# A four-stage attention pipeline on one core: the tables that place its instructions are replaced, and a hardware loop over three batches is written out

**Trace summary.** One profiled execution on the slowest core, in us unless ns is written; L12 is line 12 of the kernel. 1 busy time (PEld: TensorE's weight loads), 2 busy tenths in 40 slices (PEclk: granted clock), 3 DMA queues, 4 the chain that ended last, 5 costly groups with the idle time before them and its releaser, 6 DMA issues.

```text
span 1706.9 us, 21368 instructions
## 1 busy us (share of the span) xinstructions
PE 1478.4 (87%) x6666; PEld 718.6 (42%) x6666; DVE 1045.4 (61%) x1920; ACT 821.1 (48%) x1530; POOL 266.4 (16%) x305
## 2 busy tenths in 40 slices
PE   7679789999989998998999988999888898865982
PEld 5436445443544445443544454444433353322330
DVE  4543385877568665858386846876685656463501
ACT  1123202566447652766266634665276527642671
POOL 6003112101220113010400122012201130100000
PEclk9889767999999999999999999999999998885996
DMA  2000022002310322030401131032203120321001
GB/s 55 13 13 7 7 50 50 13 14 50 64 25 1 75 40 43 7 75 3 82 7 39 38 63 28 2 75 33 44 1 75 26 47 5 75 33 31 15 12 38
DMA packets 31574, 58.71 MB, mean 34 GB/s; under 512 B 14679, under 2 KB 16863, under 8 KB 31457
## 3 DMA queue, kind: packets, MB, share of 16 engines
q1 hardware_dynamic: 26272, 48.31, 12.8%
q0 software_dynamic: 4160, 6.83, 2.8%
q10 hardware_dynamic: 1024, 2.10, 0.8%
HBM read 14.37 MB, written 4.50 MB: 11 GB/s over the span
## 4 chain that ended last, share of the span: by engine, by line
PE 52%; DVE 11%; SPq 11%; DMA 9%; issue 8%; ACT 8%; POOL 1%; DVEq 0%; ACTq 0%; POOLq 0%
PE ps L1456 52%; DVE mx L1401 7%; SPq L798 4%; ACT p L1130 4%; SPq L795 4%; DMA inverse_sums<-inv 3%; DMA qp<-q3h 3%; SPq L771 2%; DMA invw<-inverse_sums 1%; DMA acc<-inverse_sums 1%; DMA kp<-k3l 1%; DVE mx L1397 1%; ACT hn L1038 1%; ACT vt L1110 1%; ACT L1130 1%
## 5 line engine op out<-in xcount | busy, mean ns | idle before, releaser
L1401 DVE TENSOR_REDUCE mx<-ps 128x1 f32<-128x512 f32 x1024 | 629.2, 682 | 122.3 <-PE ps L1456 119.8
L1130 ACT ACTIVATE p<-ps 128x512 f32<-128x512 f32 x1024 | 543.9, 603 | 314.9 <-PE ps L1456 314.1
L1456 PE MATMUL ps<-kp,qp 63*128 63x512 f32 x1024 | 347.2, 482 | 57.7 <-DMA kp<-k3l 23.2
L1456 PE MATMUL ps<-qp,kp 64*128 64x512 f32 x1024 | 362.4, 469 | 23.3 <-ACT p L1130 22.3
L1456 PE MATMUL ps<-p,vt 128*32 128x512 f32 x2048 | 290.9, 627 | 25.0 <-ACT p L1130 22.9
L1456 PEld LDWEIGHTS ps<-qp,kp 64*128 64x128 f32 x1024 | 151.5, 189 | 333.6 <-ACT p L1130 258.9
L1456 PEld LDWEIGHTS ps<-kp,qp 63*128 63x128 f32 x1024 | 161.2, 198 | 152.9 <-DVE mx L1401 65.2
L1090 ACT ACTIVATE p<-ps 128x512 f32<-128x512 f32 x128 | 76.4, 598 | 246.3 <-PE ps L1456 239.8
L955 POOL TENSOR_TENSOR acc<-acc,p 128x512 f32<-128x512 f32 x96 | 122.7, 1278 | 113.1 <-ACT p L1090 106.7
L1456 PE MATMUL ps<-p,vT 128*128 128x512 f32 x256 | 123.6, 604 | 0.4 <-DVE inv L1434 0.3
L1397 DVE TENSOR_REDUCE mx<-ps 128x1 f32<-128x512 f32 x128 | 81.7, 684 | 36.4 <-PE ps L1456 36.4
(11 more groups left out here) (196 smaller groups left out, 1587.0 us busy)
## 6 DMA issues: line engine op xcount, KB each, us to landing
qp<-q3h SPq DMA_DIRECT2D x128, 64.0 KB, 3.7
xin<-in_x SPq DMA_DIRECT2D x8, 512.0 KB, 4.4
acc<-inverse_sums SPq DMA_DIRECT2D x16, 256.0 KB, 3.5
kp<-k3h POOLq DMA_DIRECT2D x64, 64.0 KB, 4.7
x3a<-x SPq DMA_DIRECT2D x8, 512.0 KB, 5.8
kp<-k3h SPq DMA_DIRECT2D x64, 64.0 KB, 3.0
x3b<-x3a SPq DMA_DIRECT2D x8, 512.0 KB, 3.4
ogc<-og SPq DMA_DIRECT2D x64, 64.0 KB, 2.4
```

Source lines behind the costliest of these rows:

```text
L1130: a.activation(p3[:, s % 2, i, :], ps[:, SB + (u + 1) % 3, :], ACT.Exp).then_inc(sem("p3_ready"), 1)
L1401: v.tensor_reduce(mx3[:, i, c, h:h + 1], ps[:, bank, :], AX.X, ALU.max).then_inc(sem("mx3_ready"), 1)
L1456: return nc.tensor.matmul(o, l, r, start=start, stop=stop)
```

**Starting point.**

- time, median of 3: 1703.62 us
- the profiled execution: 1708.7 us, span 1706.9 us
- mean granted TensorE clock: 0.918 of full speed
- PE (TensorE matmul) busy: 1478.4 us, 87%
- DVE (VectorE) busy: 1045.4 us, 61%
- ACT (ScalarE) busy: 821.1 us, 48%
- POOL (GpSimd) busy: 266.4 us, 16%
- chain that ended last: PE 52%, DVE 11%, SyncE's DMA queue 11%, DMA 9%, issue 8%, ACT 8%

**Task.**

```python
# L0: non-local block, keys and values max-pooled 2x2 (256 of them), 64 inner channels
theta = conv1x1(x, w_theta); phi = maxpool2(conv1x1(x, w_phi)); g = maxpool2(conv1x1(x, w_g))
x = bn(conv1x1(softmax(theta.T @ phi) @ g, w_W)) + x
# L1: Haar transform to 16x16, 1x1 fusion, spatial attention (7x7), channel attention, projection, inverse Haar
x = haar_idwt(relu(bn(conv1x1(ch_map * spatial, proj_w)))) + x
# L2: group norm, one-head attention over 1024 positions, 128 channels
h = group_norm(x, 16 groups); q, k, v = conv1x1(h, wq), conv1x1(h, wk), conv1x1(h, wv)
x = x + conv1x1(v @ softmax(q.T @ k * C ** -0.5).T, wp)
# L3: group norm, eight-head attention (16 channels each) over 1024 positions, then norm, MLP with gelu
q, k, v = split(conv1x1(group_norm(x, 32 groups), w_qkv))
x = x + conv1x1(heads(v @ softmax(q.T @ k * temp).T), w_out)
x = x + mlp(group_norm(x, 32 groups))
```

**Change tried.** All numbers of the three tables are replaced, and LAST no longer repeats STEADY. The loop over windows 2 to 4 is replaced by the same windows written one after the other, so every wait in them is on a constant. No instruction that computes is added or removed. The strings of `tiles` have 225 or 156 digits; here they are told by the laps of their first and last tile.

```diff
 FIRST = {
-    "scores2": (79, 81, 81, 82, 88, ...
-    "tiles": run 0 in laps 63 to 72, run 1 in 128 to 155, run 2 in 157 to 214
-    "packed": (2, 159), "packed_k": 147
+    "scores2": (79, 79, 79, 79, 80, ...
+    "tiles": run 0 in laps 44 to 57, run 1 in 129 to 155, run 2 in 168 to 222
+    "packed": (5, 136), "packed_k": 152
...
-            "L1.1": {0: 63, 2: 63, 4: 63, 8: 72, 10: 74, 13: 75, 15: 76},
+            "L1.1": {0: 43, 2: 43, 4: 49, 8: 54, 10: 54, 13: 63, 15: 63},
...
 STEADY = {
-    "inv2": (16, 19), "spread2": (16, 23), "out2": (12, 40)
-    "tiles": run 0 in laps 3 to 67, run 1 in 58 to 90, run 2 in 94 to 148
-    "packed": (3, 86), "packed_k": 87, "moved": (85, 116)
+    "inv2": (10, 25), "spread2": (24, 49), "out2": (17, 41)
+    "tiles": run 0 in laps 3 to 69, run 1 in 81 to 93, run 2 in 91 to 148
+    "packed": (0, 112), "packed_k": 85, "moved": (109, 123)
...
-            "HN": {0: 7, 2: 7, 3: 7},
+            "HN": {0: 3, 2: 3, 3: 4},
...
 LAST = {
-    "tiles": run 0 in laps 3 to 67 (as STEADY: "000413000440002020312000000010222011...")
-    "packed": (3, 86), "packed_k": 87
+    "tiles": run 0 in laps 2 to 75 ("001010000000000010011111210111202102...")
+    "packed": (2, 80), "packed_k": 72
...
         "PE": {
-            "TL": {0: 12, 2: 12, 5: 16, 7: 21, 9: 23, 11: 75, 13: 75},
+            "TL": {0: 43, 2: 43, 5: 49, 7: 55, 9: 63, 11: 81, 13: 81},
         "DVE": {
-            "TL": {1: 12, 3: 12, 4: 15, 6: 15, 8: 21, 12: 71, 14: 73},
+            "TL": {1: 43, 3: 44, 4: 45, 6: 49, 8: 55, 12: 80, 14: 80},
         "SP": {
-            "HN": {0: 7, 2: 7, 3: 7},
+            "HN": {0: 5, 2: 5, 3: 24},
...
     start()
-    window(Batch(-1))
-    for b in range(0, 2):
-        window(Batch(b))
-    with eng.Fori(2, B - 3) as b:
-        window(Batch(b))
-    for b in range(B - 3, B + 1):
+    for b in range(-1, B + 1):
         window(Batch(b))
```

More of the change, by code:

```diff
@@ L43 @@
     "late": (0, 225),
[L44 to L58, removed]
@@ L59 @@
-    "turned": {"DVE": (75, 164, 224), "PE": (74, 172, 224), "ACT": (76, 162, 222), "SP": (83, 174, 224)},
-    "moved": (63, 215),
+    "scores2": (79, 79, 79, 79, 80, 84, 84, 87, 88, 89, 91, 95, 98, 104, 109, 109),
+    "values2": (81, 81, 82, 82, 85, 85, 94, 94, 104, 105, 107, 109, 109, 112, 112, 113),
+    "copy2": (91, 110),
+    "den2": (102, 115),
+    "inv2": (87, 129),
+    "spread2": (95, 132),
+    "out2": (124, 127),
+    "base2": 29,
+    "rec2": (92, 114),
+    "vt": (3, 141),
+    "packed": (5, 136),
@@ new lines @@
+    "packed_k": 152,
+    "tiles": ("000000000000000000000000000000000000000000003120211200200200000000000000000000000000000000000000000000000000000000000000000000000000000000000000000000000000000000000000000000000000000000000000000000000000000000000000000000000",
+              "000000000000000000000000000000000000000000000000000000000000000000000000000000000000000000000000000000000000000000000000000000000110100100000410212000000011000000000000000000000000000000000000000000000000000000000000000000000",
+              "000000000000000000000000000000000000000000000000000000000000000000000000000000000000000000000000000000000000000000000000000000000000000000000000000000000000000000000000100022143300011001001212000006011000114410307003410000200"),
@@ L61 @@
+    "turned": {"DVE": (61, 195, 223), "PE": (63, 220, 223), "ACT": (50, 211, 223), "SP": (70, 170, 223)},
+    "moved": (22, 202),
     "fill": "444444444444444444000000000000000000000000000000010000000000000000000000000000000000000000000000000000000000000000000000000000000000000000000000000000000000000000000000000000000000000000000000000000000000000000000000000000000",
@@ L63 @@
         "PE": {
[9 rows of a table removed]
[9 rows of a table added]
         },
         "DVE": {
[9 rows of a table removed]
[9 rows of a table added]
         },
         "ACT": {
[9 rows of a table removed]
[9 rows of a table added]
         },
         "Pool": {
[L97 to L101, removed]
+            "LS.0": {0: 5},
+            "L1.0": {0: 5},
+            "Q2.0": {4: 28},
+            "L1.1": {0: 31},
+            "Q2.1": {4: 101},
             "Q3.0": {4: 130},
-            "L0.0": {26: 13},
-            "L0.1": {26: 35},
-            "L0.2": {26: 127},
+            "L0.0": {26: 7},
+            "L0.1": {26: 34},
+            "L0.2": {26: 128},
         },
         "SP": {
[L108 to L116, removed]
+            "LS.0": {0: 2},
+            "L1.0": {0: 19},
+            "Q2.0": {0: 19},
+            "L1.1": {0: 20},
+            "Q2.1": {0: 20},
+            "Q3.0": {0: 20},
+            "L0.0": {0: 0, 18: 5},
+            "L0.1": {0: 1, 18: 30},
+            "L0.2": {0: 30, 18: 114},
         },
@@ L122 @@
     "late": (0, 18),
[L123 to L139, removed]
+    "scores2": (1, 1, 1, 1, 2, 2, 2, 2, 7, 7, 8, 9, 9, 16, 16, 16),
+    "values2": (1, 1, 1, 2, 4, 5, 5, 7, 10, 12, 12, 12, 13, 16, 17, 19),
+    "copy2": (7, 19),
+    "den2": (8, 21),
+    "inv2": (10, 25),
+    "spread2": (24, 49),
+    "out2": (17, 41),
+    "base2": 4,
+    "rec2": (10, 20),
+    "vt": (0, 83),
+    "packed": (0, 112),
+    "packed_k": 85,
+    "tiles": ("000403140040410002004000000120001003001320110001003130002111310000200300000000000000000000000000000000000000000000000000000000000000000000000000000000000000",
+              "000000000000000000000000000000000000000000000000000000000000000000000000000000000301123040100100000000000000000000000000000000000000000000000000000000000000",
+              "000000000000000000000000000000000000000000000000000000000000000000000000000000000000000000022011121010310400111102003002112103011040003211110310311020000000"),
+    "turned": {"DVE": (74, 107, 153), "PE": (75, 122, 155), "ACT": (75, 123, 150), "SP": (59, 148, 151)},
+    "moved": (109, 123),
     "fill": "000000000000000000000000000000000000000000000000000000000000000000000000000000000000000000000000000000000000000000000000000000000000000000000000000000000000",
@@ L167 @@
             "L1": {},
-            "Q2": {4: 34},
-            "Q3": {4: 63},
+            "Q2": {4: 39},
+            "Q3": {4: 61},
             "HN": {4: 8},
-            "TL": {8: 21},
-            "L0": {26: 91},
+            "TL": {8: 23},
+            "L0": {26: 88},
         },
@@ L177 @@
             "Q3": {},
-            "HN": {0: 7, 2: 7, 3: 7},
-            "TL": {15: 80},
-            "L0": {0: 8, 18: 70},
+            "HN": {0: 3, 2: 3, 3: 4},
+            "TL": {15: 82},
+            "L0": {0: 11, 18: 82},
         },
@@ L186 @@
     "late": (0, 18),
[L187 to L193, removed]
-    "base2": 1,
-    "rec2": (9, 22),
-    "vt": (0, 85),
-    "packed": (3, 86),
-    "packed_k": 87,
-    "tiles": ("000413000440002020312000000010222011003110210111022003103000102000130000000000000000000000000000000000000000000000000000000000000000000000000000000000000000",
-              "000000000000000000000000000000000000000000000000000000000010000001000300000000000012014000300000000000000000000000000000000000000000000000000000000000000000",
-              "000000000000000000000000000000000000000000000000000000000000000000000000000000000000000000000040022000102120103140012102122010212120111231003020202030000000"),
-    "turned": {"DVE": (68, 97, 154), "PE": (71, 111, 155), "ACT": (74, 110, 152), "SP": (79, 135, 155)},
-    "moved": (85, 116),
+    "scores2": (4, 10, 17, 22, 22, 22, 26, 29, 44, 50, 52, 56, 58, 70, 72, 76),
+    "values2": (1, 1, 2, 2, 3, 4, 4, 7, 13, 13, 13, 14, 18, 20, 25, 26),
+    "copy2": (22, 18),
+    "den2": (7, 37),
+    "inv2": (4, 5),
+    "spread2": (10, 33),
+    "out2": (8, 85),
+    "base2": 18,
+    "rec2": (7, 29),
+    "vt": (0, 124),
+    "packed": (2, 80),
+    "packed_k": 72,
+    "tiles": ("001010000000000010011111210111202102210130200030002110210300120050021203210200000000000000000000000000000000000000000000000000000000000000000000000000000000",
+              "000000000000000000000000000000000000010000000000010010110100302002100100010000000000000000000000000000000000000000000000000000000000000000000000000000000000",
+              "000000000000000000000000000002001103000000000000001004420000110102221200000502060000001102000000000000000000002115100130000100000000100001000000000000000000"),
+    "turned": {"DVE": (78, 145, 2), "PE": (78, 97, 4), "ACT": (76, 98, 8), "SP": (51, 147, 32)},
+    "moved": (74, 89),
     "fill": "000000000000000000000000000000000000000000000000000000000000000000000000000000000000000000000000000000000000000000000000000000000000000000000000000000000000",
@@ L232 @@
             "L1": {},
-            "Q2": {4: 34},
-            "Q3": {4: 63},
-            "HN": {4: 8},
-            "TL": {8: 21},
-            "L0": {26: 91},
+            "Q2": {4: 30},
+            "Q3": {4: 113},
+            "HN": {4: 40},
+            "TL": {8: 56},
+            "L0": {26: 66},
         },
@@ L242 @@
             "Q3": {},
-            "HN": {0: 7, 2: 7, 3: 7},
```

(5 more changed lines are left out.)

**Forecast.** The prediction took TensorE to set the time in full windows, with some 13 us idle in each. Terms 7 + 3 + 8 + 25 = 43 us off 1703.6 gave 1661 us, range 1635 to 1690.

**Outcome.** The kernel after took 1603.38 us, the median of 4 runs from 1600.41 to 1604.70, beside 1704.11 us for the kernel before. The profiled execution took 1602.2 us with a span of 1600.1 us; PE is busy 1443.4 us (90%), DVE 1047.4 us (65%), the mean granted clock is 0.942.

A forecast was written before the change was run, and what follows sets the result against it.

The forecast's parts named there:

- The full windows: Windows 0 to 6, new STEADY table: 1 us less a window, 7 us in all, possibly wrong to either side.
- Window -1: Window before the full ones: first maxima and second wavelet stage some 20 laps earlier, heads later; 3 us less.
- Window 7: New LAST table, 1515 to 1660 us: waits for key packing and batch 6's head norm go or shrink; 25 us less.
- The loop: Ends of two loop rounds: TensorE gaps of 3.99 and 3.68 us go when written out; about 8 us less.
- The other side: STEADY's later readers bunch VectorE's maxima; TensorE waits 6 us more in seven windows, 1713 us; slower by over 0.5%: 0.04.

**Why the prediction was right in direction and wrong in size.**

A window b is the part of the program that computes the eight heads of batch b, and the stages of its neighbours around them; full windows are 0 to 6, looped ones were 2 to 4. A lap is a place in a window's table; it fixes only the order within each engine's own stream. The reader of the inverse sums is VectorE's product that scales the one-head attention of a batch by its inverse row sums, which a transfer brings.

**Main cause.** The time fell by 101 us because the new tables take stops out of TensorE's stream: over windows 0 to 6 its idle time fell from 99 to 67 us, and the same work took 1125 us of busy time instead of 1147, at a higher granted clock; in window 7 the idle time fell from 42 to 21 us and the busy time from 109 to 98 us. One kind of stop is that another engine stands in its own order at an instruction whose data is late, with work that TensorE needs queued behind it. By parts, each measured: the table of the last windows alone took 30.8 us off, the table of window -1 alone 21.6 us, the loop written out alone 10.9 us. That is 0.0371 of the 0.061 measured; the remaining 0.024, about 41 us, belongs to the table of the full windows. It is a difference, as that table was not run alone, and the intervals of the four ratios leave several us to either side. The windows' lengths agree: windows 0 to 6 lost 54 us, of which 10.9 are the loop's. The full change with VectorE's reader of the inverse sums put back from lap 17 to lap 12 has a ratio of 0.9648, and the three other parts alone give 1 - 0.0371 = 0.9629. So without the later reader the new full-window table wins nothing that shows.

**The full windows: forecast 7 us, measured 41.** This step failed. The forecast set 1 us a window, without a wait to show for it, because TensorE was 93% busy, with some 13 us of idle time per window, and the transfers kept nearly their order. Those two readings were right: the SyncE queue's order hardly changed, and the inverse sums even land 3 us later in window 1 (42 against 39 us into it) and at the same time in windows 5 and 6. What was overlooked is the other end of the transfer, and the clock. VectorE stood 37.9 us in 6 waits at the product that reads the inverse sums, and each time TensorE stopped 1.7 to 3.3 us behind it, 16.5 us in all; these stops are gone in the kernel after. TensorE's waits for the exponentials of ScalarE fell from 34.6 to 21.9 us, those for the packed keys from 10.3 to 3.6 us; those for the head norm did not fall (10.0 and 13.3 us). The sum had no term for the clock either. The mean granted clock was 0.90 to 0.99 in windows 0 to 6 and is 0.95 to 1.00, and the busy time for the same matmuls is 22 us less.

The clock does not hang on the one stop at the reader. In windows 1, 2 and 5 before, the 10 us behind this stop have a granted clock of 0.73, 0.83 and 0.73, a stretch partly at 1.2 GHz; in windows 3, 4 and 6 it is 1.00, with stops of 1.7, 1.9 and 3.2 us. In the Trainium skill, "TensorE: Matmul & The Clock Gate", section "HAM oscillation — how this bites in real kernels", a long enough wait for data makes the work behind it start at the low clock; the trace agrees in three of these six windows.

**One wait alone was not it either.** With only the reader moved on the kernel before, the wait vanished and 7.5 us came back, not 41. The stops behind ScalarE stayed (33.8 us), those for the head norm grew from 10.0 to 14.0 us, and the clock did not rise: 0.96 over the first 90 us of window 1, as before. In window 5 one stop of 3.4 us was left where ScalarE runs the gelu between two table loads (3.3 us in all) while TensorE waits for its next exponentials; in the kernel after it is 1.8 us. Which of the table's other numbers does this was not separated. The parts are not additive: moved later in the old table the reader won 7.5 us, moved back in the new one it cost 44 us. The 44 are not what the early reader cost before. In the new table nearly the whole of VectorE's wait reaches TensorE: in window 5 a wait of 6.4 us stops it for 6.4 us, where in the kernel before one of 6.6 us stopped it for 3.3. So it is shown that the new table needs the late reader. How the 41 us divide between the reader, ScalarE's order and the keys stays open.

**Window -1: forecast 3 us, measured 21.6.** This step failed too. It went by laps: some first steps 20 laps earlier, the heads 11 laps later. Yet the first maxima of the heads come 22 us earlier in time (209.4 against 231.1 us), and the last 40 us did not change. What counted was the chain to them, from the inverse sums of batch 0 over its update and norm to its heads. VectorE took up the update at 192.2 us though the sums had been sent at 178.3, with a split ahead of it that had waited 11.1 us for ScalarE. After the change it takes it up at 174.7 us, 3.8 us after the sums were sent. From the sending to the variance of the norm it took 27.0 us and now takes 13.4. This is the reading of two traces; the table was changed as a whole.

**Window 7: forecast 25 us, measured 30.8.** Near in size, and half right in mechanism. Two waits were to go or shrink. TensorE's 12.0 us at the head norm became 1.7 us, since the tail moved beside the first head group; the 12.9 us for the keys stayed as they were. The rest came from waits that the forecast did not name: those behind ScalarE's exponentials fell from 10.6 to 4.5 us, one of 3.0 us for VectorE's statistics went, and the clock behind the head norm rose from 0.67 to 0.97, which cut TensorE's busy time by 11 us. That the total came out near the forecast is in part luck. The forecast also counted four tiles of maxima in the first 18 laps of the new table; there are three, which changes nothing.

**The loop: forecast 8 us, measured 10.9 (7 to 13).** Right. TensorE's gaps of 4.0 and 3.7 us at the two returns went. The SyncE queue also stood 5.8 us at a return against 0.1 us at a straight border, and had the window's first transfers behind it. The Trainium skill, "Runtime: NRT & Kernel Launch", section "Instruction fetch mechanics", says that a taken branch to code not at hand must fetch it first; the gaps stand only at the returns, which agrees, though no run here tells the fetch from other work at a return.

**The other side.** The way to a slower kernel that was named, later readers that bunch the maxima and cost TensorE 6 us a window, did not come. TensorE's waits for the heads' maxima fell from 4.1 to 1.0 us in a run. It is the early reader that brings them in the new table: with it they are 53.3 us.

**What to carry to other kernels.**

Where streams are ordered by hand, look for the instruction that stands at a transfer while work for the busiest engine is queued behind it, and try the reader in a later place. Do not expect the whole gain from one stop: here one number won 7.5 us alone, and taking it back out of the full change cost 44 us. Read the granted clock behind each stop as well: here it fell behind three of six like ones, and the sum that left the clock out was too low. Do not bound a change by the idle time of full windows alone; the first and the last window, where few engines have work, gave 52 of the 101 us.

**What the runs showed that was not expected.**

- In windows whose TensorE is 86 to 94% busy, stops of 3.1 to 3.3 us were followed by 10 us at a clock of 0.73 to 0.83 in three windows, and one of 3.2 us by 10 us at 1.00.
- With the reader alone moved, window 1 had clocks of 0.94, 0.89 and 0.83 in three stretches of 10 us in which TensorE never waited longer than 1.2 us.
- At the return of a hardware loop the SyncE queue stood 5.8 us, longer than TensorE with 4.0 us.
- Two laps in one number of a table (GpSimd's packing at 87 instead of 85) put one issue behind a sum that waits. In the kernel with it and SyncE's old laps TensorE's waits for the keys rose from 16.5 to 42.7 us in a run, and the time was 28 us above that of the full change.
